# A graph-transformer block on one core: layer 1's plan paced one tile in four quads, ScalarE's one-hots behind a slot's steps

### What does this kernel compute?

```python
xn = layernorm(x)
# two GNN layers on xn
agg = segment_sum(h[dst], src);  deg = max(count(src), 1)
h = silu(layernorm((h + agg / deg) @ W.T + b) * g + beta)      # layer 0, then layer 1
x = x + h + mix(xn)                                            # mix: a hyperbolic linear-attention block
# feed-forward by slices, on xl = layernorm(x)
w = softmax((xl @ W_x + b_x) @ W_slice / temperature)          # 8 heads x 64 slices a node
tokens = w.T @ (xl @ W_fx);  attention among the tokens
out = x + (w @ attended) @ W_out + b_out
```

### What does the change do?

`GROUPS` becomes ten groups of four tiles and six small ones. While a tick is under 215, a stage takes its next tile four ticks behind the last one at the earliest (before: one tick). The cost limits by which the plan packs a tick are other numbers. ScalarE makes the one-hots of layer 0 behind a slot's steps instead of ahead of them; those of layer 1 come in two halves, each behind a tick's steps. The row loads and stores that a step sets off are issued two ticks later instead of one.

```diff
-GROUPS = [6, 6, 6, 6, 6, 6, 5, 4, 2, 1, 1, 1]
+GROUPS = [4] * 10 + [3, 2, 2, 1, 1, 1]
-PE_COST = {"W": 1.9, "L": 1.0, "D": 0.35, "H": 1.4, "T": 0.35}
-DVE_COST = {"N": 1.6, "M": 1.5, "X": 1.8, "Z": 1.1, "S": 1.5, "V": 1.5, "B": 0.45, "U": 0.6}
+PE_COST = {"W": 1.6, "L": 2.1, "D": 0.6, "H": 1.6, "T": 0.6}
+DVE_COST = {"N": 1.6, "M": 1.4, "X": 1.9, "Z": 1.0, "S": 1.3, "V": 1.3, "B": 0.45, "U": 0.5, "R": 0.2, "Q": 0.4}
+EVEN_UNTIL = 215
+EVEN_PACE = 4
...
     while nxt["W"] < NT:
+        even = tick < EVEN_UNTIL
+        dve_room = 2.4 if tick < NQ else 3.5
...
-                if items and (pe + PE_COST.get(st, 0) > 2.3 or dve + DVE_COST.get(st, 0) > 3.1):
+                if st not in "SRVQ" and k and tick - at[st, k - 1] < (EVEN_PACE if even else 1):
                     break
-                if any(s0 == st for s0, _ in items) and st not in "SRVQ":
+                if items and (pe + PE_COST.get(st, 0) > 2.2 or dve + DVE_COST.get(st, 0) > dve_room):
                     break
...
+                def first_half(grp):
+                    for k in range(GRP // 2):
+                        act.activation(away_b[:, k, :], iota_row[:, :], ACT.Abs, bias=s_row[:, grp * GRP + k:grp * GRP + k + 1])
+
-                def onehots(grp, l=l):
+                def onehots(grp, rest=False, l=l):
...
-                    for k in range(GRP):
+                    for k in range(GRP // 2 if rest else 0, GRP):
...
-                    window(onehots_ahead, mix_slot)
+                    for grp in range(AHEAD):
+                        onehots(grp)
+                    for half in range(HALVES):
+                        if half < SLOTS:
+                            mix_slot(half)
+                        onehots_ahead(half)
...
                     for tick, items in enumerate(PLAN):
-                        if tick % 2 == 0 and tick // 2 + AHEAD < NSG:
-                            onehots(tick // 2 + AHEAD)
                         set_up(tick)
                         for st, k in items:
                             second_step(st, k)
-                        for st, k in PLAN[tick - 1] if tick else []:
+                        for st, k in PLAN[tick - 2] if tick >= 2 else []:
                             move_rows(st, k)
+                        if tick // 2 + AHEAD < NSG:
+                            if tick % 2 == 0:
+                                first_half(tick // 2 + AHEAD)
+                            else:
+                                onehots(tick // 2 + AHEAD, rest=True)
```

More of the change, by code:

```diff
@@ L81 @@
 FED = {"tok": 1, "osT": 2, "attn": 3}
-GROUPS = [6, 6, 6, 6, 6, 6, 5, 4, 2, 1, 1, 1]
+GROUPS = [4] * 10 + [3, 2, 2, 1, 1, 1]
 assert sum(GROUPS) == NT
 STAGES = ("W", "N", "M", "L", "D", "C", "Q", "V", "X", "Z", "R", "S", "B", "H", "T", "U")
-PE_COST = {"W": 1.9, "L": 1.0, "D": 0.35, "H": 1.4, "T": 0.35}
-DVE_COST = {"N": 1.6, "M": 1.5, "X": 1.8, "Z": 1.1, "S": 1.5, "V": 1.5, "B": 0.45, "U": 0.6}
+AFTER = {"T": "U", "H": "T", "B": "H", "X": "Z", "D": "C", "L": "D", "M": "L", "N": "M", "W": "N", "R": "S", "Q": "V"}
+PE_COST = {"W": 1.6, "L": 2.1, "D": 0.6, "H": 1.6, "T": 0.6}
+DVE_COST = {"N": 1.6, "M": 1.4, "X": 1.9, "Z": 1.0, "S": 1.3, "V": 1.3, "B": 0.45, "U": 0.5, "R": 0.2, "Q": 0.4}
 X1_RING, BASE_RING, XL_RING = 3, 3, 3
+EVEN_UNTIL = 215
+EVEN_PACE = 4
 def second_layer_plan():
@@ L98, in second_layer_plan @@
     counts = {st: len(GROUPS) if st in "SRVQ" else NT for st in STAGES}
-    before = {"T": "U", "H": "T", "B": "H", "X": "Z", "D": "C", "L": "D", "M": "L", "N": "M", "W": "N", "R": "S", "Q": "V"}
     last_of = {"S": "B", "V": "X"}
     group_first = {"Z": "R", "C": "Q"}
-    room = {("U", 2): "T", ("Z", 2): "X", ("C", XL_RING): "W", ("T", 1): "H"}
+    room = {"U": (2, "T"), "Z": (2, "X"), "C": (XL_RING, "W"), "T": (1, "H")}
     tick = 0
     while nxt["W"] < NT:
+        even = tick < EVEN_UNTIL
+        dve_room = 2.4 if tick < NQ else 3.5
         pe, dve, items = 0.0, 0.0, []
@@ L109, in second_layer_plan @@
                 need = []
-                if st in before:
-                    need.append((before[st], k))
+                if st in AFTER:
+                    need.append((AFTER[st], k))
                 if st in last_of:
@@ L115, in second_layer_plan @@
                     need.append((group_first[st], group_of[k]))
-                for (other, n), done in room.items():
-                    if other == st and k >= n:
-                        need.append((done, k - n))
+                if st in room and k >= room[st][0]:
+                    need.append((room[st][1], k - room[st][0]))
                 if any(at.get(one, tick) >= tick for one in need):
@@ L787, in onehots_ahead @@
                 def onehots_ahead(half):
-                    if half == 0:
-                        for grp in range(AHEAD):
-                            onehots(grp)
                     if half + AHEAD < NSG:
@@ L992, in _ @@
                             second_step(st, k)
-                        for st, k in PLAN[tick - 1] if tick else []:
+                        for st, k in PLAN[tick - 2] if tick >= 2 else []:
                             move_rows(st, k)
-                    assert all(st not in "UX" for st, k in PLAN[-1])
+                        if tick // 2 + AHEAD < NSG:
[3 more added lines that the diff above has]
+                                onehots(tick // 2 + AHEAD, rest=True)
+                    assert all(st not in "UX" for items in PLAN[-2:] for st, k in items)
             act.wait_ge(s("tail_made"), 1)
```

### Where does the old version spend its time?

How to read it: one execution, slowest core, us unless ns; L and a number is a source line. 1 busy time by engine, 2 the same in 40 slices (tenths; PEclk the granted TensorE clock), 3 DMA queues, 4 the chain that set the end, 5 groups by cost and what they waited for, 6 DMA issues and landing times.

```text
span 3021.6 us, 35181 instructions
## 1 busy us (share of the span) xinstructions
PE 2264.3 (75%) x9037; PEld 1622.0 (54%) x9037; DVE 1504.1 (50%) x3513; ACT 1600.5 (53%) x3861; POOL 1522.8 (50%) x1591
## 2 busy tenths in 40 slices
PE   2376588778788788787669476768787877778699
PEld 1253366556565565565545354545454645555368
DVE  8899835555555555556127613343433334345511
ACT  5220276667667667666626465464554555565322
POOL 0000376566555656657740577576756676674000
PEclk9687699998999899999887787989887988889889
DMA  7110133233232333323361444243424343343322
GB/s 177 34 51 0 50 111 100 84 96 96 88 89 87 97 90 101 99 86 101 111 147 52 121 121 142 87 142 94 139 75 133 97 139 114 111 134 91 87 54 60
DMA packets 132041, 293.68 MB, mean 97 GB/s; under 512 B 31098, under 2 KB 76506, under 8 KB 128975
## 3 DMA queue, kind: packets, MB, share of 16 engines
q0 software_dynamic: 75584, 208.18, 23.6%
q1 hardware_dynamic: 17266, 44.84, 5.6%
q10 hardware_dynamic: 39000, 38.41, 4.2%
HBM read 259.31 MB, written 32.00 MB: 96 GB/s over the span
## 4 chain that ended last, share of the span: by engine, by line
PE 46%; DVE 25%; ACT 9%; POOL 8%; issue 7%; DMA 3%; ACTq 1%; DVEq 1%; SPq 0%; POOLq 0%
PE ps L1222 15%; POOL whole L671 8%; PE ps L1241 7%; DVE whole L1942 5%; PE ps L1376 4%; PE ps L1471 3%; DVE arena_a L1553 3%; ACT arena_b L782 3%; PE ps L1258 3%; DVE arena_a L1554 3%; PE ps L1381 2%; DMA arena_b<-mix_rows 2%; PE ps L1310 2%; PE ps L1239 1%; ACT whole L784 1%
## 5 line engine op out<-in xcount | busy, mean ns | idle before, releaser
L671 POOL DMA_INDIRECT whole<-table,arena_a x1568 | 1513.7, 965 | 1010.4 <-issue 457.1
L1222 PE MATMUL ps<-whole 128*125 x3968 | 1024.7, 412 | 210.3 <-issue 85.0
L1222 PEld LDWEIGHTS ps<-whole 128*125 128x125 f32 x3968 | 797.0, 205 | 394.2 <-issue 262.4
L1888 DVE TENSOR_TENSOR whole<-ps,whole 125x257 f32 (+1 forms) x496 | 210.4, 424 | 1091.7 <-PE ps L1222 1069.5
L782 ACT ACTIVATE arena_b<-iota_row,arena_a 128x125 f32<-128x125 f32 (+1 forms) x1984 | 600.4, 387 | 98.5 <-PE ps L1222 46.6
L784 ACT ACTIVATE whole<-arena_b,ones 128x1000 f32<-128x1000 f32 (+1 forms) x248 | 279.9, 1129 | 8.1
L1241 PE MATMUL ps<-arena_b,whole 128*125 128x384 f32 x400 | 225.9, 704 | 0.0
L1239 PE MATMUL ps<-arena_b,ones 3*125 3x384 bf16 x100 | 46.3, 463 | 164.8 <-ACTq L825 164.8
L1942 DVE RECIPROCAL whole<-whole 125x512 f32<-125x512 f32 x50 | 167.7, 3353 | 1.7
L812 ACT ACTIVATE whole<-whole 125x512 f32<-125x512 f32 x50 | 31.6, 631 | 251.4 <-DVE whole L1946 251.4
L1239 PEld LDWEIGHTS ps<-arena_b,ones 3*125 3x125 bf16 x100 | 15.3, 153 | 233.5 <-issue 233.5
(11 more groups left out here) (437 smaller groups left out, 3133.2 us busy)
## 6 DMA issues: line engine op xcount, KB each, us to landing
whole<-table,arena_a POOLq DMA_INDIRECT x1568, 2.8
table<-whole SPq DMA_DIRECT2D x9, 1120.0 KB
whole<-table ACTq DMA_DIRECT2D x50, 125.0 KB
mix_rows<-whole ACTq DMA_DIRECT2D x50, 125.0 KB
arena_a<-table ACTq DMA_DIRECT2D x50, 125.0 KB
arena_b<-in_x_dram ACTq DMA_DIRECT2D x50, 125.0 KB
arena_b<-mix_rows ACTq DMA_DIRECT2D x50, 125.0 KB
x_rows<-whole ACTq DMA_DIRECT2D x50, 125.0 KB
```

The costliest lines, as they stand in the source:

```text
L671: pool.indirect_dma_start(gat[:, GRP * slot + k, 0:D], None, table[l], bass.IndirectOffsetOnAxis(ap=s_dst[:, n:n + 1], axis=0)).then_inc(s ...
L1222: mm = pe.matmul(ps[0:PT, banks[at % len(banks)], 0:width], onehot[:, ROUND * (r % 2) + QS * k + n, :], gat[:, bass.ds(slots[QS * k + n], ...
L1888: dve.tensor_tensor(to, ps[0:PT, banks[at % len(banks)], 0:width].unsqueeze(1), to, ALU.add).then_inc(s("agg_added"), 1)
```

### How long did it take before?

| what | value |
|---|---|
| median of 3 runs | 3014.8 us (3012.59 to 3029.4) |
| the profiled execution's own time | 3023.39 us |
| its span in the profile | 3021.6 us |
| mean granted TensorE clock | 0.867 |
| TensorE busy | 2264.3 us (75%) |
| TensorE weight loads | 1622.0 us (54%) |
| ScalarE busy | 1600.5 us (53%) |
| GpSimd busy | 1522.8 us (50%) |
| VectorE busy | 1504.1 us (50%) |

### What did the forecast say?

GpSimd's gathers and TensorE's bursts were taken to bound layer 1's quads by turns. Of GpSimd's 104.6 us of slot waits 55 us were to come back: 3015 - 55 = 2960 us, range 2905 to 3015.

### Faster or slower?

New time over old: 0.964, so faster.

The kernel after takes 2907.5 us (median of 4 runs, 2903.82 to 2913.01) against 3013.7 us in the same series: a ratio of 0.964, 95% interval 0.9609 to 0.9671. That is 106 us faster, about twice the forecast gain.

A forecast was written before the change was run, and what follows sets the result against it.

The forecast's parts named there:

- the forecast gain: Over the stretch where layer 1's 248 quads are summed: 55 us off 3015 us; chance of faster 0.78.
- The bound: Layer 1's quads: GpSimd and TensorE take turns; GpSimd alone needs about 972 of 1077 us, TensorE loses time in bursts.
- a little over half: Layer 1's quads: of GpSimd's 104.6 us waiting for free slots, 55 us were to come back.
- some 90% busy: TensorE's expected load in layer 1's quads after the change, the reason for taking only 55 us.
- some 870 us of matmuls: TensorE in layer 1's quads: 540.7 us of quads, with the other matmuls about 870 us in all.
- The mechanism: Layer 1's quads: four quads between two tiles of a stage should mostly remove waits for logits' bank and row loads.
- The waits for the logits' bank: TensorE in layer 1's quads: 28 waits, 83.3 us, for VectorE to free the bank; should mostly go.
- The waits for residual rows: Layer 1's quads: waits for the row loads should mostly go with four quads between a stage's tiles; no separate size.
- Eight more pairs of table loads: ScalarE: four more groups make eight more roots, each a 1.28 us table load and one back, about 20 us.
- The drain: Behind the last quad: some 50 us of mostly VectorE and TensorE work, length kept within 10 us.
- Layer 0: One-hots still alternate with the slots' steps, only one group later; counted as nothing.
- The rival: Layer 1: latencies keep the stalls; table loads add 20 us, the drain 5 us: 3040 us; chance of slower 0.11.

### Why was the prediction right in direction and half as large as it should have been?

**The main cause.** The gain comes from one number of the plan: the cost of a logits step on TensorE, 2.1 instead of 1.0. With TensorE's cost numbers alone put into the kernel before, it took 2907.0 us, 0.9624 of before; the whole change gives 0.964. The old plan let 30 of 49 logits stand in the same tick as VectorE's read of the bank that they write. In each of these ticks TensorE finished its quad, waited for VectorE to do its part of the tick (1.4 to 3.83 us, 88.5 us over 30), and then often did the logits in part at the lower clock (the four products took 2.96 us on average, against 1.98 at the full clock; about 29 us over 30). Meanwhile no quad was consumed, the ring of gathered rows filled, and GpSimd stopped: 104.6 us before, 0.3 us after the change and 5.3 us with TensorE's numbers alone. The same number also spreads a group of six over two more ticks. By an estimate from the traces TensorE's own steps would fall only some 3 us behind the gathers in a burst of the old plan without the waits, so that this can be a small part at most; the old plan with a second bank for the logits, which would show it, was not run.

**The bound was named rightly.** GpSimd's gathers were said to need about 972 us of the 1077 us stretch, with only its 104.6 us of slot waits to give back. After the change the slot waits are 0.3 us and the stretch is 972 us long. That it came out to the microsecond is luck: layer 1's gathers began 2.4 us later and took 9.7 us longer, and the last quad followed 13.1 us sooner on the last gather. GpSimd now issues gather upon gather, 1.26 us each with its gap (990 us for 784).

**The step that failed: "a little over half" of the slot waits, 55 us.** All of them came back, 104.3 of 104.6 us. The half rested on TensorE being some 90% busy afterwards, from some 870 us of matmuls that were taken as fixed. Summing the groups of instructions overstated them, as their times overlap: the stretch's own total was 820.6 us. Nor were they fixed: part of that time was the stalls' own doing, through the lower clock behind many of the gaps. Over the stretch TensorE's busy time fell to 773.8 us while its granted clock rose from 0.86 to 0.91; 28 us of the fall are the logits products alone, 116.5 us before and 88.5 after. So TensorE was 80% busy and held GpSimd up for 0.3 us.

**A term that was left out.** The last quad comes 11.7 us behind the last gather instead of 24.8. The forecast had no term for that 13.1 us, and took GpSimd's 104.6 us as the most that could come back; the gain was 106 us. What makes these 13.1 us stays open.

**The mechanism was right in kind and wrong in its part.** The waits for the logits' bank were named, and they are what went. But the pace of four ticks was held to remove them, and neither it nor the groups do so by themselves: without the pace the new kernel took 2916.8 us, with the old groups 2918.1 us, while the pace alone, added to the kernel before, took 2958.8 us and the groups of four alone 2999.5 us. What GpSimd waits for slots falls with the number of logits that share a tick with the read that frees their bank: 104.6 us with 30 in the kernel before, 95.7 us with 24 under the groups alone, 16.9 us with 10 under the pace alone, and at most 5.3 us with none, in every plan near 2910 us. The time follows less closely, as the drain behind the last quad differs too: it was 75 us in the kernel before, 58 us with the groups alone and 97 us with the pace alone. The waits for residual rows, which were to go along, did go in the whole change, but that is not where the gain came from: with TensorE's numbers alone they stayed at 41.1 us and the gain was whole.

**What was to stand against it.** Eight more pairs of table loads were expected for four more groups, 20 us of ScalarE. The trace counts 38 loads ahead of layer 1's roots, tanh and exponentials (19 + 10 + 9) against 40 before (20 + 9 + 11): none came. The drain was said to keep its length within 10 us, and did, 71.3 us against 74.7, though its length had been put at some 50 us. Layer 0 was counted as nothing: layer 1's first gather starts at 1689.1 us against 1686.7.

**The rival.** A slower kernel, 3040 us, was to come from stalls that latencies make and not bursts. The first half of that was close to the truth, as the stall is a round trip between two engines inside one tick; but the plan moves the two ends of the trip into different ticks, and it is gone. ScalarE's part of the change, put alone on the old plan, did slow the kernel, to 3068.0 us (1.0152 of before), with VectorE's waits for residual rows up from 44.9 to 118.9 us and GpSimd's slot waits from 104.6 to 160.2 us; under the new plan it makes no difference (2910.7 us without it).

### What carries over to other kernels?

In a plan that all engines walk in the same order, look for a step that in one tick waits for another engine's step of the same tick: the first engine then pays the other's whole tick, and what it does next may run at the lower clock. A cost number of a packer acts first by which steps it keeps out of one tick, so look at the list it makes before pricing its pace or its group sizes. When the engine that sets the bound stands still only because another one stalls, and the stall goes entirely, its whole waiting time can come back, as 104.3 of 104.6 us did here; and the busy time of the stalling engine is not fixed.

### What did the runs show of the hardware?

Behind one gap of 3.75 us in TensorE's work, the granted clock was 0.50 over the 4.45 us that followed, and the same four products took 3.78 us instead of 1.98. Not every gap does this: of 30 waits of 1.4 to 3.83 us, 7 were followed by four products at 3.77 us or more and 7 by four at 1.98. On average such a wait cost the logits products 1.0 us on top of the gap, which the idle times of the profile don't show: it stands there as busy time.
